# Experts' weights loaded as 112, 15 and 128 rows in place of 127, with new job lists

## The edit

The transfer of the experts' first 127 rows is cut into one of 112 rows and one of 15. The last row is written to all 128 partitions and not to 127. The two transfers of the gates' weights have 128 rows each. The semaphore's target goes from 48 to 64, and the subtractions still work on 127 partitions. All four job lists have a new order. GpSimd's list is shown whole, of TensorE's and VectorE's the middle; ScalarE's is left out.

```diff
@@ -168,14 +168,14 @@
         Wkv_sb = sb("Wkv_sb", [P, 2, CX])
         Wo_sb = sb("Wo_sb", [P, C])
         We_sb = sb("We_sb", [P, E, C])
-        We_last = sb("We_last", [P - 1, E, C])
+        We_last = sb("We_last", [P, E, C])
         WeH = sb("WeH", [P, E, C], F32R)
         WeL = sb("WeL", [P, E, C], F32R)
         WT = sb("WT", [P, 3 * C])
         WctxT = sb("WctxT", [CX, 2 * C])
         WoT = sb("WoT", [P, C])
-        Wg_sb = sb("Wg_sb", [P - 1, E])
-        Wg_last = sb("Wg_last", [P - 1, E])
+        Wg_sb = sb("Wg_sb", [P, E])
+        Wg_last = sb("Wg_last", [P, E])
         WgS = sb("WgS", [P, GW])
 
         ident = sb("ident", [P, P])
@@ -347,12 +347,13 @@
             for b in range(2, B):
                 sp.dma_start(x_sb[:, b], xv[b]).then_inc(x_in[b], 16)
             sp.dma_start(bo_b[:], row(bo).to_broadcast([P, C])).then_inc(bo_in, 16)
-            sp.dma_start(Wg_sb[:], Wg[0:P - 1]).then_inc(Wg_in, 16)
-            sp.dma_start(Wg_last[:], Wg[P - 1:P].to_broadcast([P - 1, E])).then_inc(Wg_in, 16)
+            sp.dma_start(Wg_sb[:], Wg).then_inc(Wg_in, 16)
+            sp.dma_start(Wg_last[:], Wg[P - 1:P].to_broadcast([P, E])).then_inc(Wg_in, 16)
             sp.wait_ge(Wg_zeroed, 2)
             sp.dma_start(WgS[P - 1:P, 0:E], row(bg)).then_inc(bg_in, 16)
-            sp.dma_start(We_sb[0:P - 1], We[:, 0:P - 1].rearrange("e h o -> h e o")).then_inc(We_in, 16)
-            sp.dma_start(We_last[:], We[:, P - 1:P].rearrange("e h o -> h e o").to_broadcast([P - 1, E, C])).then_inc(We_in, 16)
+            for r in (slice(0, P - 16), slice(P - 16, P - 1)):
+                sp.dma_start(We_sb[r], We[:, r].rearrange("e h o -> h e o")).then_inc(We_in, 16)
+            sp.dma_start(We_last[:], We[:, P - 1:P].rearrange("e h o -> h e o").to_broadcast([P, E, C])).then_inc(We_in, 16)
             sp.dma_start(We_sb[P - 1:P], be.rearrange("(a e) o -> a e o", a=1)).then_inc(We_in, 16)
 
             stores = 0
@@ -419,8 +420,8 @@
 
             def weS_(p, n):
 
-                pool.wait_ge(We_in, 48)
-                pool.tensor_tensor(We_sb[0:P - 1], We_sb[0:P - 1], We_last[:], ALU.subtract).then_inc(WeS_made, 1)
+                pool.wait_ge(We_in, 64)
+                pool.tensor_tensor(We_sb[0:P - 1], We_sb[0:P - 1], We_last[0:P - 1], ALU.subtract).then_inc(WeS_made, 1)
 
             def weL_(p, n):
 
@@ -430,7 +431,7 @@
             def wgS_(p, n):
 
                 pool.wait_ge(Wg_in, 32)
-                pool.tensor_tensor(WgS[0:P - 1, 0:E], Wg_sb[:], Wg_last[:], ALU.subtract).then_inc(WgS_made, 1)
+                pool.tensor_tensor(WgS[0:P - 1, 0:E], Wg_sb[0:P - 1], Wg_last[0:P - 1], ALU.subtract).then_inc(WgS_made, 1)
 
             def e01_(p, n):
 
@@ -565,7 +566,7 @@
 
             def weH_(p, n):
                 act.wait_ge(WeS_made, 1)
-                act.wait_ge(We_in, 48)
+                act.wait_ge(We_in, 64)
                 act.copy(WeH[:], We_sb[:]).then_inc(WeH_made, 1)
 
             def exp_(p, n):
```

```diff
 TENSOR = """
...
-    score 2 0 23   den 1 0 6   qkv 7 0 01   score 2 1 67   score 2 2 23   qkT 6 0 4   value 2 0 5   score 2 4 67
-    value 2 1 -   l2T 0 0 4   qkT 7 0 0   proj 1 0 12   value 2 2 -   denT 1 0 3   gate 0 0 0   value 2 3 -
-    score 3 0 67   value 2 4 -   score 3 3 01   den 2 0 4   proj 2 0 52   score 3 1 67   denT 2 0 3   value 3 0 4
-    score 3 2 01   l2T 1 0 6   gateT 0 0 7   value 3 1 -   score 3 4 23   value 3 2 -   gate 1 0 5   value 3 3 -
-    gateT 1 0 5   low 0 3 6   value 3 4 -   den 3 0 7   proj 3 0 01   denT 3 0 7   high 0 0 2   low 0 2 3   high 0 1 6
-    low 0 0 4   low 0 1 5   high 0 2 3   high 0 3 7   l2T 2 0 4   low 1 3 2   low 1 2 5   gate 2 0 4   low 1 1 2
...
+    score 2 3 23   score 2 1 45   qkv 7 0 67   score 2 4 23   den 1 0 4   l2T 0 0 5   score 2 0 23   score 2 2 01
+    qkT 6 0 4   gate 0 0 5   value 2 0 2   qkT 7 0 3   value 2 1 -   proj 1 0 50   value 2 2 -   denT 1 0 1
+    gateT 0 0 3   score 3 1 67   value 2 3 -   den 2 0 4   value 2 4 -   score 3 3 01   score 3 0 67   proj 2 0 25
+    score 3 2 01   denT 2 0 3   high 0 0 4   high 0 2 6   value 3 0 7   l2T 1 0 0   value 3 1 -   high 0 3 1
+    value 3 2 -   score 3 4 23   high 0 1 0   value 3 3 -   low 0 3 5   value 3 4 -   den 3 0 1   proj 3 0 23
+    denT 3 0 4   gate 1 0 0   low 0 2 1   low 0 1 0   gateT 1 0 5   low 0 0 6   high 1 2 7   high 1 1 1   l2T 2 0 0
...
 VECTOR = """
...
-    ssq 4 0   ssq 5 0   qkn 4 0   qkn 5 0   x2 0 0   qkL 5 0   qkL 4 0   stats2 0 0   ssq 6 0   apply2 0 0   qkn 6 0
-    ssq 7 0   qkL 6 0   qkn 7 0   l2L 0 0   qkL 7 0   x2 1 0   stats2 1 0   apply2 1 0   x2 2 0   logits 0 0   l2L 1 0
-    stats2 2 0   mark 0 0   logits 1 0   top 0 0   mark 1 0   apply2 2 0   top 1 0   x2 3 0   sum 0 0   stats2 3 0
-    l2L 2 0   sum 0 1   logits 2 0   apply2 3 0   mark 2 0   sum 1 1   l2L 3 0   top 2 0   sum 1 0   logits 3 0
...
+    ssq 7 0   qkn 6 0   l2L 0 0   qkn 7 0   qkL 6 0   qkL 7 0   x2 1 0   logits 0 0   stats2 1 0   mark 0 0   apply2 1 0
+    x2 2 0   stats2 2 0   l2L 1 0   top 0 0   sum 0 1   sum 0 0   apply2 2 0   x2 3 0   logits 1 0   mark 1 0
+    stats2 3 0   top 1 0   l2L 2 0   sum 1 1   apply2 3 0   logits 2 0   mark 2 0   l2L 3 0   top 2 0   sum 1 0
+    logits 3 0   sum 2 1   mark 3 0   top 3 0   sum 2 0   sum 3 1   sum 3 0
...
 GPSIMD = """
-    ident 0 0   rstd1 0 0   blanks 0 0   rstd1 1 0   ctx_rstd 0 0   rstd1 3 0   rstd1 2 0   rq 0 0   rq 1 0   ctx_rk 0 0
-    rq 3 0   xbo 1 0   xbo 0 0   rstd1 6 0   rstd1 7 0   rstd1 4 0   rstd1 5 0   rq 2 0   e01 0 0   e23 0 0   rq 4 0
-    rq 5 0   weS 0 0   e01 1 0   e23 1 0   xbo 2 0   wgS 0 0   rstd2 0 0   rq 6 0   rq 7 0   e01 2 0   e23 2 0
-    rstd2 1 0   weL 0 0   e01 3 0   e23 3 0   rstd2 2 0   xbo 3 0   pair 0 1   pair 0 0   rstd2 3 0   res 0 0   res 0 1
-    pair 1 1   pair 1 0   res 1 1   pair 2 1   res 1 0   pair 2 0   res 2 1   pair 3 1   res 2 0   res 3 1   pair 3 0
     res 3 0
+    ident 0 0   rstd1 0 0   blanks 0 0   rstd1 1 0   ctx_rstd 0 0   rstd1 3 0   rstd1 2 0   rq 0 0   rq 1 0   rq 3 0
+    xbo 1 0   wgS 0 0   rq 2 0   ctx_rk 0 0   rstd1 4 0   weS 0 0   rstd1 5 0   rstd1 6 0   e23 0 0   rstd1 7 0
+    e01 0 0   rq 5 0   rq 4 0   xbo 0 0   e01 1 0   e23 1 0   rstd2 0 0   rq 6 0   rq 7 0   e01 2 0   e23 2 0   weL 0 0
+    xbo 2 0   rstd2 1 0   e23 3 0   rstd2 2 0   e01 3 0   xbo 3 0   pair 0 1   res 0 1   pair 0 0   rstd2 3 0   pair 1 1
+    res 0 0   res 1 1   pair 1 0   res 1 0   pair 2 1   pair 2 0   res 2 1   res 2 0   pair 3 1   pair 3 0   res 3 1
 """
...
```

More of the change, by code:

```diff
@@ L27 @@
 TENSOR = """
[L28 to L32, removed]
@@ L33 @@
-    score 1 4 23   value 1 2 -   qkT 5 0 0   value 1 3 -   qkT 4 0 2   value 1 4 -   qkv 6 0 45   score 2 3 01
-    score 2 0 23   den 1 0 6   qkv 7 0 01   score 2 1 67   score 2 2 23   qkT 6 0 4   value 2 0 5   score 2 4 67
-    value 2 1 -   l2T 0 0 4   qkT 7 0 0   proj 1 0 12   value 2 2 -   denT 1 0 3   gate 0 0 0   value 2 3 -
-    score 3 0 67   value 2 4 -   score 3 3 01   den 2 0 4   proj 2 0 52   score 3 1 67   denT 2 0 3   value 3 0 4
-    score 3 2 01   l2T 1 0 6   gateT 0 0 7   value 3 1 -   score 3 4 23   value 3 2 -   gate 1 0 5   value 3 3 -
@@ L38 @@
-    gateT 1 0 5   low 0 3 6   value 3 4 -   den 3 0 7   proj 3 0 01   denT 3 0 7   high 0 0 2   low 0 2 3   high 0 1 6
-    low 0 0 4   low 0 1 5   high 0 2 3   high 0 3 7   l2T 2 0 4   low 1 3 2   low 1 2 5   gate 2 0 4   low 1 1 2
-    gateT 2 0 4   low 1 0 6   high 1 3 3   high 1 1 5   high 1 2 7   high 1 0 6   l2T 3 0 2   low 2 2 4   gate 3 0 7
-    low 2 3 0   low 2 1 1   gateT 3 0 4   low 2 0 7   high 2 1 5   high 2 2 0   high 2 3 6   high 2 0 4   low 3 2 7
-    low 3 3 1   high 3 2 0   high 3 3 2   low 3 0 1   low 3 1 3   high 3 1 4   high 3 0 5
+    xT 0 0 0   weights 0 0 1   xT 1 0 0   qkv 0 0 23   qkv 1 0 01   ctxT 0 0 4   xT 3 0 5   qkv 3 0 67   xT 2 0 5
@@ new lines @@
+    qkT 0 0 2   weights2 0 0 3   qkv 2 0 45   qkT 1 0 0   maskT 0 0 1   ckv 0 0 23   score 0 0 01   score 0 1 67
+    qkT 3 0 0   value 0 0 1   score 0 2 67   qkT 2 0 4   value 0 1 -   ckT 0 0 5   score 0 3 23   value 0 2 -
+    score 0 4 67   value 0 3 -   score 1 1 23   value 0 4 -   xT 5 0 0   xT 4 0 4   score 1 4 67   score 1 3 23
+    qkv 5 0 45   score 1 0 67   qkv 4 0 23   score 1 2 01   value 1 0 6   den 0 0 7   proj 0 0 01   value 1 1 -
+    xT 6 0 7   denT 0 0 4   value 1 2 -   qkT 5 0 5   value 1 3 -   qkT 4 0 7   value 1 4 -   xT 7 0 4   qkv 6 0 01
@@ L43 @@
+    denT 3 0 4   gate 1 0 0   low 0 2 1   low 0 1 0   gateT 1 0 5   low 0 0 6   high 1 2 7   high 1 1 1   l2T 2 0 0
+    high 1 3 4   low 1 3 5   low 1 2 6   gate 2 0 0   high 1 0 2   low 1 0 0   gateT 2 0 3   low 1 1 5   l2T 3 0 4
+    low 2 2 0   low 2 3 3   gate 3 0 4   high 2 2 5   gateT 3 0 4   high 2 3 6   low 2 0 7   low 2 1 1   high 2 1 0
+    high 2 0 2   low 3 2 3   low 3 3 1   high 3 3 4   low 3 0 5   high 3 2 3   low 3 1 6   high 3 0 2   high 3 1 7
 """
 SCALAR = """
```

(21 more changed lines are left out.)

## What the kernel has to compute

```python
def xattn(x, latents, mask):          # x: context, latents: layernorm of x
    xn, ln = layernorm(x, ln_x_g, ln_x_b), layernorm(latents, ln_l_g, ln_l_b)
    q = ln @ Wq.T
    kv = concatenate([xn @ Wkv.T, ln @ Wlkv.T], axis=1)
    k, v = kv[..., :128], kv[..., 128:]
    qn, kn = rmsnorm(q, qn_g) * SCALE, rmsnorm(k, kn_g)      # per head of 64
    attn = softmax(where(full_mask, einsum('bhid,bhjd->bhij', qn, kn), -big))
    return merge_heads(attn @ v) @ Wo.T + bo

def ffn(x):
    gates = softmax(x @ Wg + bg)
    top_k_gates, top_k_idx = top_k(gates, 2)
    all_out = einsum('bsh,eho->bseo', x, W) + b
    return sum(top_k_gates[..., None] * take_along_axis(all_out, top_k_idx[..., None], axis=2), axis=2)

x = x + xattn(ctx_768, _layernorm(x), mask)
x = x + ffn(_layernorm(x))
```

## The kernel as it stood

| what | value |
| --- | --- |
| median of 3 runs | 141.39 us (141.09 to 141.41) |
| the profiled execution | 141.41 us, its span 139.6 us |
| TensorE busy | 105.5 us (76%) |
| VectorE busy | 82.4 us (59%) |
| ScalarE busy | 67.9 us (49%) |
| GpSimd busy | 81.8 us (59%) |
| TensorE's mean granted clock | 0.908 |
| experts' weights, two loads | 508.0 KB each |

### One profiled run, no edit

The page is one execution under the profiler, slowest core; times in us unless marked ns, Lnnn a source line. Parts: engine busy times, 40 slices in busy tenths (PEclk is TensorE's granted clock), DMA queues, the critical chain, the costliest instruction groups (busy, mean ns, idle before and its releaser), DMA issues.

```text
span 139.6 us, 2250 instructions
## 1 busy us (share of the span) xinstructions
PE 105.5 (76%) x651; PEld 58.4 (42%) x651; DVE 82.4 (59%) x334; ACT 67.9 (49%) x153; POOL 81.8 (59%) x92
## 2 busy tenths in 40 slices
PE   0575969999999992000089999999999998499940
PEld 0242646434463341000034463453368774377620
DVE  0627989954637161000004447599679999969980
ACT  2242675777776554000005881465365884256640
POOL 1632899899760000008995791469802899338893
PEclk9999999999999999555555999999999999779997
DMA  4444000000000000000000000000000011101121
GB/s 126 87 121 144 16 22 24 22 26 22 24 22 26 22 22 22 22 22 2 0 0 0 0 5 0 0 0 7 0 0 0 0 37 46 38 2 38 38 75 38
DMA packets 6600, 3.90 MB, mean 28 GB/s; under 512 B 2252, under 2 KB 6204, under 8 KB 6589
## 3 DMA queue, kind: packets, MB, share of 16 engines
q1 hardware_dynamic: 5757, 3.40, 8.1%
q10 hardware_dynamic: 832, 0.36, 0.9%
HBM read 2.71 MB, written 1.05 MB: 27 GB/s over the span
## 4 chain that ended last, share of the span: by engine, by line
PE 41%; issue 21%; DVE 14%; POOL 13%; SPq 5%; DMA 2%; ACT 2%; POOLq 1%; DVEq 0%
PE PS L999 11%; PE PS L981 8%; POOL rqk L406 5%; PE PS L933 4%; PE PS L1018 4%; DVE part L871 3%; DMA mask<-in_mask_BxS_bk_dram 2%; PE PS L1039 2%; DVE l L804 2%; PE PS L1082 2%; POOL pair L473 2%; PE PS L1083 2%; PE PS L1084 2%; POOL e L440 2%; SPq L340 2%
## 5 line engine op out<-in xcount | busy, mean ns | idle before, releaser
L636 ACT ACTIVATE scaled<-PS,w 128x128 f32<-128x128 f32 x64 | 17.8, 378 | 8.1 <-PE PS L1084 5.2
L804 DVE TENSOR_SCALAR l<-x,mv,rstd 128x127 f32<-128x127 f32 x16 | 8.5, 595 | 21.3 <-POOL rstd L460 21.3
L586 ACT ACTIVATE probs<-PS,shift 128x1024 f32<-128x1024 f32 x16 | 17.6, 1116 | 5.0 <-PE PS L981 4.2
L1018 PE MATMUL PS<-e,ones 128*32 128x256 f32 x64 | 5.1, 447 | 17.1 <-POOL e L447 17.1
L999 PE MATMUL PS<-probs,V_sb 128*64 128x512 f32 x64 | 17.3, 618 | 0.0
L473 POOL TENSOR_TENSOR pair<-scaled 128x512 f32<-128x512 f32 x8 | 10.3, 1288 | 11.4 <-ACT scaled L636 11.1
L423 POOL TENSOR_TENSOR We_sb<-We_sb,We_last 127x1024 f32<-127x1024 f32 x1 | 2.3, 2338 | 22.3 <-DMA We_sb<-in_L_ffn_b_dram 22.3
L933 PE MATMUL PS<-WT,lnT 128*128 128x384 f32 x32 | 14.6, 592 | 0.6 <-DVE KL L730 0.4
L1082 PE MATMUL PS<-WeH,l2H 128*128 128x512 f32 x32 | 14.0, 438 | 0.4 <-DVE acc L871 0.3
L406 POOL TENSOR_TENSOR rqk<-msq,half 128x8 f32<-128x8 f32 x8 | 13.3, 1658 | 0.7
L1083 PE MATMUL PS<-WeL,l2H 128*128 128x512 f32 x32 | 13.1, 411 | 0.0
(11 more groups left out here) (131 smaller groups left out, 235.9 us busy)
## 6 DMA issues: line engine op xcount, KB each, us to landing
out_dram<-x SPq DMA_DIRECT2D x8, 128.0 KB, 1.7
x_sb<-in_x_dram SPq DMA_DIRECT2D x3, 256.0 KB, 3.5
We_sb<-in_L_ffn_W_dram SPq DMA_DIRECT2D x1, 508.0 KB
We_last<-in_L_ffn_W_dram SPq DMA_DIRECT2D x1, 508.0 KB
x_sb<-in_x_dram SPq DMA_DIRECT2D x2, 128.0 KB, 2.6
Wlkv_sb<-in_L_xattn_Wlkv_dram ACTq DMA_DIRECT2D x1, 128.0 KB, 3.0
ctx_sb<-in_ctx_dram SPq DMA_DIRECT2D x1, 115.5 KB
Wkv_sb<-in_L_xattn_Wkv_dram ACTq DMA_DIRECT2D x1, 96.0 KB, 3.2
```

What stands on the lines that cost most here:

```text
L586: act.activation(probs[p % 2][n][:], ps[:], ACT.Exp, bias=shift[:, 0:1], scale=1.0).then_inc(probs_made, 1)
L636: last = act.activation(scaled[k][:, n % 2, e], ps[:, e], ACT.Copy, scale=w[:, m, e:e + 1])
L1018: last = pe.matmul(bank("den", p, 0)[r, 0:c], ones[0:rows], src[0:rows, h, g * c:(g + 1) * c], start=(i == 0), stop=(i == len(sources) - 1))
```

## Forecast, written ahead of the run

The prediction took one wait, for the experts' weights loading at 22 GB/s, to bound the kernel. 141.4 - 19.8 + 1.5 - 1 = 122.1 us, between 118.0 and 126.0 us in 8 cases of 10.

## Measured

Change in run time: -12.8%.

The changed kernel takes 123.2 us (median of 10 runs, 122.79 to 124.03), the kernel before 141.4 us (12 runs, 141.03 to 141.89). The ratio is 0.8719 with a 95% interval of 0.8697 to 0.8742, which is 18.2 us off. The profiled execution took 123.99 us, its span is 122.2 us. Some executions of a kernel are over 1.5% slower than its fastest, so the ratios compare fast runs alone while the medians are of all runs: without the slow ones the new transfers with the old lists took 121.62 us (121.88 of all), the late wait 122.29 (122.48) and the late issue 121.38 (121.53), and on the chip of the last two experiments the kernel before took 138.37 to 139.69 us in three of eleven runs and 140.68 to 141.62 in the others.

The account below looks back on a forecast made before the run.

Parts of the forecast that it names:

- What makes the transfer slow: DMA from about 14 us: 22 to 26 GB/s for some 47 us is the rate of two 127-row expert loads.
- When the weights land: Expert loads: the new shapes move 1.1 MB at 120 GB/s in about 9 us, there at 24 to 26 us.
- The main term: TensorE from 53.4 us: the 17.1 us idle hole goes, plus 2.75 us from half-clock work; 19.8 us off.
- The subtraction, 1.5 us back: GpSimd's nearly full front: the last row's 2.34 us subtraction moves in among powers that release the front; 1.5 us back.
- The sums ahead of the last residual, 1 us off: New lists: `sum 0` of the first batch's experts goes ahead of residual `x2 3`; 1 us off, uncertain in sign and size.
- The two small terms: The subtraction in GpSimd's front, 1.5 us back, and `sum 0` ahead of the last batch's residual, 1 us off.
- The strongest way to slower: Last row's load stays at 22 GB/s, landing near 61 us, GpSimd waiting from 26: about 155 us; chance of slower 0.03.

Follow-up runs that it names:

- the late wait: Kernel before, slow 127-row transfers kept, with only the last row's subtraction moved down GpSimd's list behind the sums of batch 2: 122.48 us.
- the late issue: Old lists with transfers of 112, 15 and 128 rows, issued only once the first scores are done: 121.53 us, against 121.88 with early issue.
- the last two experiments: Changed kernel with the subtraction and a ScalarE copy moved later: 123.03 us; old lists with fast loads issued after the first scores: 121.53 us.

## Review

### Why the prediction was right in the main and off in two terms

**The cause.** The time fell because GpSimd no longer waits 22.3 us for the experts' weights in the middle of its list, with the sums that TensorE needs behind that wait. That was shown from two sides. With the new transfers alone, all lists as before, the kernel took 121.88 us against 141.18. With the old transfers, still at 22 GB/s, and only the job that waits for them moved behind the sums of batch 2, it took 122.48 us. Either removes the wait, and either gives the whole gain; as the second kept the gates' weights on 127 rows, their transfers are not needed for it. The new lists by themselves give none: with the old transfers they took 159.26 us.

**What makes the transfer slow.** The forecast read 22 GB/s off the page and took the loads of 127 rows for the cause. With the last row alone written to 127 partitions again and everything else as changed, DMA moved 23 GB/s at a share of 0.08, GpSimd waited 14.3 us for the weights, and the kernel took 136.44 us against 123.2. The Trainium skill has a rule for this, in "DMA: Bandwidth & Descriptors", section "Why a DMA increments its semaphore by 16 and not by 1": a transfer runs on the largest number of engines, at most 16, that divides the sizes of the outermost dimensions of both sides, so 127 partitions go on one engine and 128 on all. By that rule 112 rows are spread over 16 engines and 15 rows over 15. The trace agrees: a share of 0.07 to 0.08 with 127 partitions, near the 0.0625 of one engine, and 0.76 from 14 to 20 us with the new shapes. Other counts of rows were not tried.

**When the weights land.** Forecast: 24 to 26 us, at 120 GB/s. Measured in the changed kernel: DMA is at rest from 20 us on, with up to 204 GB/s in the slices before. The loads were faster than counted and were issued 2.4 us earlier, and that made no difference, since the subtraction's turn came at 26.36 us.

**The main term, 17.1 + 2.75 = 19.8 us.** The forecast took TensorE's idle stretch and added half of the 5.51 us that it then worked at half the granted clock. This is the step that carried the sum, and both of its parts are borne out. With the new transfers alone the kernel lost 19.3 us (19.6 without its longest run). The traces of the kernel before and of the one with only the wait moved down its list have the same order of jobs on TensorE, and their spans are 139.6 and 119.6 us. These are TensorE's rows of the kernel before, from the matmuls that it had waited for (70.49 us, 1.93 us long) to the next scores:

```profile
73.20 2.93 PE L933 MATMUL PS<-WT,lnT 128*128 128x384 f32 x4
76.06 0.63 PE L981 MATMUL PS<-QH,KH 64*128 64x512 f32 x2
```

and these are the same jobs with the wait moved, at full clock:

```profile
53.12 1.07 PE L1018 MATMUL PS<-e,ones 128*32 128x256 f32 x16
...
54.55 1.56 PE L933 MATMUL PS<-WT,lnT 128*128 128x384 f32 x4
56.04 0.50 PE L981 MATMUL PS<-QH,KH 64*128 64x512 f32 x2
```

TensorE gets there 17.4 us earlier (70.49 - 53.12) and needs 2.9 us in place of 5.6 for the jobs behind it, which is 2.65 us more: 20.0 us, the difference of the two spans. It is worth seeing why the first part is 17.1 and not the 22.3 us that GpSimd sat idle: TensorE had work for 12.4 us of GpSimd's wait (53.4 - 41.0), and GpSimd needed 7.2 us more after it (70.5 - 63.3) before TensorE could go on. What counts is the hole in the engine that is busy all around it, here TensorE, which works 47.6 of the 49 us from 14 to 63 us once the wait is moved.

**The subtraction, 1.5 us back.** This term missed. The forecast said that 2.34 us more in the full front of GpSimd's list would hold up the powers behind them. With the subtraction moved from 26 to 43 us in the new lists, the kernel took 123.03 us against 123.2. With the new lists GpSimd waits for others in that stretch anyway, 2.17 us at the powers of batch 2 alone, and these moved by only 0.3 us, of which 0.25 us was there before the place of the subtraction.

**The sums ahead of the last residual, 1 us off.** The forecast counted it as a gain that VectorE adds up the experts' outputs of batch 0 (`sum 0`) before the last batch's residual and not after it. The new lists as a whole went the other way; the forecast called the term uncertain in sign and size. Between the new and the old lists, both with fast loads, stand 123.2 and 121.88 us (121.62 without its longest run), and on one chip 123.03 and 121.53 (121.38 without its two longest): the new lists cost 1.3 to 1.7 us. Two traces show where. This is VectorE's timeline of the changed kernel:

```profile
77.43 0.38 DVE L795 BATCH_NORM_AGGREGATE mv<-stat 128x2 f32<-128x6 f32 x4
...
82.57 0.61 DVE L872 SCALAR_TENSOR_TENSOR acc<-PS,w,part 128x128 f32<-128x128 f32 x2
...
86.99 0.25 DVE L776 RECIPROCAL rden<-PS 128x4 f32<-128x4 f32 x2 [2.79 <-PE PS L1028]
...
92.47 0.38 DVE L795 BATCH_NORM_AGGREGATE mv<-stat 128x2 f32<-128x6 f32 x4
```

with TensorE's denominators of the last batch at

```profile
83.92 1.07 PE L1019 MATMUL PS<-e,ones 128*32 128x256 f32 x16
```

and these are the same of the kernel with the old lists, the slow transfers and the wait moved down:

```profile
77.75 0.38 DVE L794 BATCH_NORM_AGGREGATE mv<-stat 128x2 f32<-128x6 f32 x4
...
90.17 0.38 DVE L794 BATCH_NORM_AGGREGATE mv<-stat 128x2 f32<-128x6 f32 x4
```

```profile
81.56 1.07 PE L1018 MATMUL PS<-e,ones 128*32 128x256 f32 x16
```

The statistics of batch 2's second layernorm are reached at nearly the same time, 77.4 and 77.8 us. Those of batch 3 come 15.0 us later with the new lists and 12.4 us later with the old ones, and so in every kept trace, whatever the transfers: 15.0 in the four with the new lists, 12.4 in the four with the old. VectorE has done the sums by 83.2 us and the normalisation behind them by 84.2, and then waits 2.79 us for TensorE's denominators. These start 6.5 us after batch 2's statistics with the new lists and 3.8 us after them with the old. In between TensorE now does three jobs of experts (`high` and `low`, about 0.9 us each) in place of one, and a score and a value job more. The forecast looked at VectorE's list and left out that the sums pull their matmuls forward in TensorE's, which was full. That TensorE's order is what costs the time is read from these traces; no run puts back that part of the lists alone. The 2.6 us of this stretch are also more than the 1.3 to 1.7 us between the medians, and where the rest comes back isn't shown: from batch 3's statistics to the end the kernel takes 29.7 us in the trace of the changed kernel (granted clock 0.88 there), 28.4 in that with the subtraction moved (0.98) and 29.4 in that with the old lists (0.90), so in these three traces that stretch is the shorter the higher the clock.

**The sum.** 141.4 - 19.8 + 1.5 - 1 = 122.1 us was forecast and 123.2 measured. The main term measured 19.3 us in place of 19.8. The two small terms were to add 0.5 us, and their parts measure about 0 for the subtraction and 1.3 to 1.7 us for the new lists as a whole. One miss charged 1.5 us for nothing, the other was 2.3 to 2.7 us too low; that they cancel in part, and leave the sum only 1.1 us off, is luck.

**The strongest way to slower** was that the loads stay slow while GpSimd is at the wait by 26 us: 155 us. The new transfers were not slow. With the old transfers and the new lists this did occur, at 159.26 us, with a wait of 37.2 us, so the forecast's 155 us was 4 us short of it.

### What to carry to other kernels

Where a load's rate stands at a small, steady figure (here 22 GB/s at a DMA share of 0.07) for far longer than its bytes need at the rate of its neighbours, look at its partition count: 112, 15 and 128 partitions together took under 10 us where two times 127 took 50. A slow load is only as dear as its wait: moving one job down an in-order list was worth as much (122.48 us) as making the load fast (121.88 us). And when a list is reordered, count a job together with the jobs on other engines that must come with it.

### What was not expected

A slow transfer holds the queue that issues it. With transfers of 127 partitions the issue rows behind them on the same queue lasted 22.34 and 23.85 us, and 25.16 us with one of them left, against 0.40 and 1.18 us with the new shapes. A later load on that queue would by these rows have been issued late as well, which was not tried; here nothing else stood behind them but the bias and the stores of the end.

The same reordering that costs 1.3 to 1.7 us with the new transfers costs 18.1 us with the old (159.26 against 141.18 us), since it brings the wait forward from 41 to 26 us. The effects of the two parts of the change don't add up: -19.3 us for the transfers alone, +18.1 us for the lists alone, -18.2 us for both.
